# Storing the edge indices a second time, in the order in which a turn of gathers loads them

## The diff under test

A second DRAM array `src_by_turn` holds both lists of indices by turn, partition and chunk. It is written during the pass "values": in each of the 28 turns SyncE issues two copies from DRAM to DRAM, one for each list, of 14 KB each. The layers and the convolutions load `idx` from it, with one piece of 112 bytes for each partition; the scores load as before, in pieces of 16 bytes. The first layer waits for the copies.

```diff
--- before.py
+++ after.py
@@ -73,6 +73,7 @@
 
 
         src_d = dram("src_padded", (2, EP), i32)
+        idx_d = dram("src_by_turn", (2, CHUNKS // RING, P, RING * J), i32)
         attr_d = dram("edge_attr_padded", (EP, ED))
         dst_d = dram("dst_padded", (EP,))
         steps_d = dram("step_table_rows", (2 * P,), i32)
@@ -272,6 +273,7 @@
         batches_moved = sem("batches_moved")
         sort_reloaded = sem("sort_reloaded")
         idx_loaded = [sem("idx_loaded0"), sem("idx_loaded1")]
+        idx_laid = sem("idx_laid")
         rows_landed = [sem(f"rows_landed{r}") for r in range(RING)]
         gates_landed = [sem(f"gates_landed{r}") for r in range(RING)]
         values_landed = [sem(f"values_landed{r}") for r in range(RING)]
@@ -587,6 +589,12 @@
                 sp.load(regs, free_at[0:1, ds(first, count)])
                 return [sp.snap(r, donate=True) & 255 for r in regs], regs
 
+            def lay_idx(turn):
+
+                for n in range(2):
+                    sp.dma_start(idx_d[n:n + 1, ds(turn, 1)].rearrange("t g p (c j) -> (t g p) c j", j=J),
+                                 idx_by_turn[n:n + 1, ds(turn, 1)].rearrange("t g p c j -> (t g p) c j")).then_inc(idx_laid, 16)
+
             def chunk_pass(k, kind, read_sem, read_base, table=0, also=None):
 
 
@@ -595,8 +603,13 @@
                 gates_before = (k - L1_PASS) * TURNS
 
                 def load_idx(turn, half):
-                    sp.dma_start(idx[:, half, :, :], idx_by_turn[ds(table, 1), ds(turn, 1)].rearrange("t g p c j -> p (t g c) j"))\
-                        .then_inc(idx_loaded[half], 16)
+                    if kind == "scores":
+                        sp.dma_start(idx[:, half, :, :], idx_by_turn[ds(table, 1), ds(turn, 1)].rearrange("t g p c j -> p (t g c) j"))\
+                            .then_inc(idx_loaded[half], 16)
+                    else:
+                        sp.dma_start(idx[:, half, :, :].rearrange("p c j -> p (c j)"),
+                                     idx_d[ds(table, 1), ds(turn, 1)].rearrange("t g p e -> (t g p) e"))\
+                            .then_inc(idx_loaded[half], 16)
 
                 def fill(c, r):
 
@@ -627,6 +640,8 @@
                     back = r >= SPILL_LAG
                     spill(turn * RING + (r - SPILL_LAG), (r - SPILL_LAG) % RING, turn if back else turn - 1)
 
+                if kind == "edges":
+                    sp.wait_ge(idx_laid, 16 * 2 * TURNS)
                 if gathers:
                     load_idx(0, 0)
                 if kind in ("edges", "rows"):
@@ -646,6 +661,8 @@
                         spill(r - SPILL_LAG, r - SPILL_LAG, 0)
                 if also is not None:
                     also()
+                if kind == "values":
+                    lay_idx(0)
 
                 def make_turn(turn, half, more=True):
 
@@ -666,6 +683,8 @@
                             if r == 1 and early:
                                 wait_alone(sp, "sp", score_added, freed[0])
                                 store_scores(turn - 2)
+                    if kind == "values":
+                        lay_idx(turn)
                     if gathers and more:
                         load_idx(turn + 1, 1 - half)
                     for reg in regs:
```

## The program it belongs to

```python
def _L0_gnn_ref(h, src, dst, Wk, bk, Wq, bq, Wv, bv, Wa, ba, rel_att, rel_msg, rel_pri, skip):
    ...
    score = jnp.einsum('ehd,ehd->eh', q[dst], k[src]) * rel_pri / SQRT_DK
    ...                                    # softmax over the edges of a node
    m = v[src] * attn[:, :, None]
    t = jax.ops.segment_sum(m, dst, num_segments=N).reshape(N, DIM)
    ...
def _L1_gnn_ref(x, edge_attr, We, be, W1, b1, W2, b2, gamma, beta, edge_index):
    ...
    for l in range(L):                     # L = 4
        msg = jax.nn.relu(x[src] + ea)
        agg = jax.ops.segment_sum(msg, dst, num_segments=n)
        ...
def _gcn_conv(x, row, col, norm, W, b, n_nodes):      # twice
    h = x @ W
    msg = h[row] * norm[:, None]
    out = jax.ops.segment_sum(msg, col, num_segments=n_nodes)
    return out + b
def _L3_gnn_ref(x, edge_index, W, W_self):
    messages = jnp.take(x, src, axis=0) @ W
    aggr_out = jax.ops.segment_sum(messages, tgt, num_segments=x.shape[0])
    return aggr_out + x @ W_self
```

## Where the time went without the edit

| what | value |
|---|---|
| time, median of 3 runs | 8966.95 us (8957.97 to 8971.15) |
| profiled execution: time, span | 8970.58 us, 8968.8 us |
| GpSimd (POOL) busy | 6385.8 us, 71% of the span |
| TensorE (PE) busy, mean granted clock | 5620.8 us, 63%; 0.756 |
| VectorE (DVE), ScalarE (ACT) busy | 3036.9 us, 1221.7 us |
| DMA packets; of these under 512 B | 948126; 414507 |
| moved through DMA | 946.53 MB, mean 106 GB/s |
| scores, softmax, values | to about 1150 us, 1240 us, 1720 us |
| layers, convolutions | 1720 to about 5950 us, from there to the end |

### Its profile

One profiled execution on the slowest core, in us unless ns is written; L12 is line 12 of the kernel. 1 busy time (PEld: TensorE's weight loads), 2 busy tenths in 40 slices (PEclk: granted clock), 3 DMA queues, 4 the chain that ended last, 5 costly groups with the idle time before them and its releaser, 6 DMA issues.

```text
span 8968.8 us, 146930 instructions
## 1 busy us (share of the span) xinstructions
PE 5620.8 (63%) x23750; PEld 3959.1 (44%) x23751; DVE 3036.9 (34%) x7227; ACT 1221.7 (14%) x2511; POOL 6385.8 (71%) x6737
## 2 busy tenths in 40 slices
PE   4667637677886778767786677744445444544455
PEld 2444436444453445444454444433444334433445
DVE  4445565312342233312243234422223123332222
ACT  2111036411121111111111111100000000000000
POOL 4777745477776777677776777757776777767776
PEclk8677679889998889988998898955555555555555
DMA  7999844333333333333333333311221122211221
GB/s 203 269 273 283 239 137 118 97 103 103 107 107 93 105 104 107 95 105 102 105 107 97 102 101 105 104 47 53 56 55 53 53 54 56 55 50 53 56 57 53
DMA packets 948126, 946.53 MB, mean 106 GB/s; under 512 B 414507, under 2 KB 681958, under 8 KB 947556
## 3 DMA queue, kind: packets, MB, share of 16 engines
q0 software_dynamic: 213248, 462.82, 18.5%
q1 hardware_dynamic: 626384, 393.18, 15.9%
q10 hardware_dynamic: 108436, 89.99, 3.1%
HBM read 799.72 MB, written 152.12 MB: 106 GB/s over the span
## 4 chain that ended last, share of the span: by engine, by line
POOL 35%; issue 27%; DMA 25%; PE 7%; DVE 3%; POOLq 1%; SPq 1%; DVEq 0%; ACT 0%; ACTq 0%
POOL rows L794 29%; DMA rows<-node_rows,idx 21%; POOL sums L794 5%; PE ps_big L1028 3%; DMA sums<-kv_rows,idx 2%; PE ps_seg L949 2%; DMA rows<-value_rows_by_edge 1%; POOLq L352 1%; PE ps_big L949 1%; POOL rows L823 0%; PE ps_mm L973 0%; PE ps_big L878 0%; PE ps_t L961 0%; SPq L610 0%; PE ps_t L1016 0%
## 5 line engine op out<-in xcount | busy, mean ns | idle before, releaser
L794 POOL DMA_INDIRECT rows<-node_rows,idx x5488 | 5351.2, 975 | 1910.2 <-issue 1420.0
L1543 DVE SCALAR_TENSOR_TENSOR onehots<-iota_f,win_base,dst_ch 128x512 f32<-128x512 f32 x1722 | 1295.4, 752 | 4976.8 <-PE ps_seg L949 4789.5
L949 PE MATMUL ps_seg<-rows,onehots 128*128 x6864 | 1536.8, 398 | 1701.9 <-POOLq L785 1509.4
L949 PEld LDWEIGHTS ps_seg<-rows,onehots 128*128 128x128 f32 x6864 | 1344.9, 292 | 1886.2 <-issue 1881.5
L1028 PE MATMUL ps_big<-q_res,ident 128*128 (+1 forms) x1960 | 1161.1, 677 | 878.5 <-POOLq L785 854.5
L949 PEld LDWEIGHTS ps_seg<-onehots 128*128 128x128 f32 x7840 | 1127.0, 207 | 734.5 <-issue 515.4
L949 PE MATMUL ps_seg<-onehots 128*128 128x128 f32 x7840 | 1121.7, 290 | 184.8 <-DVE sums L1563 184.7
L1028 PE MATMUL ps_big<-rows,ident 128*128 (+1 forms) x1960 | 1124.1, 659 | 0.0
L1250 ACT ACTIVATE onehots<-ps_big 128x512 f32<-128x512 f32 x980 | 585.3, 597 | 3372.1 <-PE ps_big L1028 3369.9
L794 POOL DMA_INDIRECT sums<-kv_rows,idx x784 | 771.0, 983 | 249.0 <-issue 220.3
L1028 PEld LDWEIGHTS ps_big<-q_res,ident 128*128 128x128 f32 x1960 | 324.1, 207 | 971.9 <-issue 965.8
(11 more groups left out here) (205 smaller groups left out, 2509.9 us busy)
## 6 DMA issues: line engine op xcount, KB each, us to landing
q_res<-gates_by_edge SPq DMA_DIRECT2D x784, 256.0 KB
rows<-node_rows,idx POOLq DMA_INDIRECT x5488
rows<-dst_padded SPq DMA_DIRECT2D x196, 256.0 KB, 5.1
value_rows_by_edge<-sums SPq DMA_DIRECT2D x196, 256.0 KB, 4.8
gates_by_edge<-gate ACTq DMA_DIRECT2D x196, 256.0 KB
rows<-value_rows_by_edge SPq DMA_DIRECT2D x196, 256.0 KB, 3.1
node_rows<-h_res ACTq DMA_DIRECT2D x49, 448.0 KB
sums<-kv_rows,idx POOLq DMA_INDIRECT x784
```

The source lines that it names most:

```text
L794: pool.indirect_dma_start(target[:, r, j, :], None, table, bass.IndirectOffsetOnAxis(ap=idx[:, half, r, j:j + 1], axis=0)).then_inc(rows_l ...
L949: last = nc.tensor.matmul(banks[u % len(banks)][:, 0:width], onehots[:, u, j, :], rhs(j), start=j == 0, stop=j == J - 1)
L1543: V.scalar_tensor_tensor(onehots[:, u, :, :], of_window_.rearrange("p (a n) -> p a n", a=1).to_broadcast([P, J, P]), win_base[:, ds(w, 1)] ...
```

## Measured

The kernel needs nearly the same time, 0.46% more.

The changed kernel took 8998.01 us in the median (8994.68 to 9009.56), the kernel before on the same chip 8959.17 us: a ratio of 1.0046, 95% interval 1.0035 to 1.0057, some 40 us slower. The profiled execution spans 8993.3 us, 24.5 us more than the profiled one of before, which at 8970.58 us is one of the longest of its kernel.

A forecast was written before the change was run, and what follows sets the result against it. The prediction took GpSimd, not the index loads, to pace the gathers that bound the kernel where the new layout is read. It summed 8967 - 5 + 3 to about 8965 us, range 8940 to 8995.

The forecast's parts named there:

- the price of a copy: Values pass: 896 small pieces under 1 us besides latency, perhaps doubled by writing to DRAM; 2 to 4 us for a pair.
- The issue of a pair: Values pass: issuing the two copies of a turn was put at 0.8 us.
- The step on slack: Values pass: with turns of about 16 us and seven ring slots, delays mostly absorbed; 0 to 10 us allowed for the pass.
- The way to the slower side: Values pass: value loads queue behind copies, GpSimd starts late, 28 turns lose 2 us each, 9023 us; slower by over 0.2%: 0.20.
- The gain: Layers: if half of the 112 index loads cost gathers 0.1 to 0.2 us each, the new layout saves 5 to 10 us.
- The first layer's wait for the copies: Start of the first layer: its wait for the copies ends before its other waits.

## Looking back

### Why the prediction was wrong

It said 8965 us, within 8940 to 8995, no measurable difference; it came out at 8998 us, 0.46% slower than the 8959 us of the kernel before.

**The main cause.** The 56 reordering copies, 896 pieces of 16 bytes each from DRAM to DRAM, made the pass of the weighted sum 43 us longer: the layers began at 1762.1 us instead of 1718.9. Behind a pair of copies the DMA engines move little for about 7 us (in the turn looked at, 1 GB/s for 3 us, then 41 GB/s for 4 us, with 300 GB/s in the stretch ahead and 276 in the one behind), and the value load issued next lands 9 us later; over all value loads the median went from 3.1 to 6.4 us. With the copies alone, and the old loads everywhere, the kernel was as slow (ratio to the kernel before 1.0055). With the same bytes copied at the same places of the program in 16 pieces instead of 896 it was as fast as before (0.9997), though its layers still began 5.2 us later: the first pair stands ahead of the first refill of the ring, and its issue took SyncE over 18 us with either kind of copy. So about 38 of the 43 us are due to the small pieces, read from one execution of each (two executions with the same copies differed by 8.7 us there).

**The step that failed: the price of a copy.** The prediction took it from a load of 25088 pieces of 16 bytes into SBUF in 16.5 us, allowed a doubling for the write to DRAM, and came to 2 to 4 us for a pair and 0 to 10 us for the pass, of which its sum took 3; the pass came out 43 us longer. Both halves of that estimate hold by themselves. Loads of the same 896 pieces into SBUF landed in 2.9 us and stores of 896 pieces of 16 bytes from SBUF to DRAM left value loads at 3.7 us, at ratios of 1.0003 and 1.0002. The direct copy isn't the sum of the two: issued in the first layer a copy landed in 9.0 us in the median, against 2.4 us for one in 16 pieces in the values pass. Why it isn't stays open. It may be that the pieces go from DRAM to DRAM, or that they are written to neighbouring addresses, which the stores from SBUF were not. The issue of a pair was put too low as well, but matters less: 0.8 us in the prediction, 2.2 us in the turn looked at. A row of a load can't stand in for a direct copy in DRAM with small pieces. The Trainium skill, page "DMA: Bandwidth & Descriptors", section "Why small descriptors are slow (HBM only)", names a fixed overhead of some cycles for each packet and 32 bytes of metadata; loads and stores of 16 bytes would pay these as the copies do, and here they did not show the delay, so by these runs that rule doesn't explain the loss.

**The step on slack was half right.** The prediction reckoned with turns of 16 us and a ring of seven slots that absorbs the delay of one load in seven. In the second half of the pass this is so: turns of 18.3 us, and 2.5 us lost in 14 of them. In the first half it isn't: between chunks 14 and 49 a turn took 11.1 us before and between 49 and 98 14.1 us, the delay of some 6 us didn't fit, and 41 us were lost up to chunk 98. The average turn hid this.

TensorE waited more in the first half, and its clock fell. The stretch from 1250 to 1470 us, before and then after (us, busy time by engine, granted clock, DMA share, GB/s):

```profile
1250.00:1470.00 220.00, 154.29 (x1037) 134.33 (x1035) 97.28 (x241) 142.00 (x384) 134.83 (x223) 0.95 0.53 146
```

```profile
1250.00:1470.00 220.00, 142.29 (x855) 129.41 (x854) 77.91 (x188) 115.16 (x313) 110.95 (x187) 0.81 0.63 124
```

The mean granted clock went from 0.95 to 0.81 (1.00 is 2.4 GHz and 0.50 is 1.2 GHz), and a matmul took 166 ns in the mean instead of 149. The fall goes with the waits: while TensorE stood still from 1261 to 1276 us in the kernel after, its clock was 0.50. Whether it added to the 41 us, since with slower matmuls slots come free later, wasn't separated.

**The way to the slower side was the right one.** Value loads queued behind the copies, GpSimd started late on them: the prediction gave it 2 us for each of 28 turns and 9023 us in all, and what came was 9.9 us between chunks 7 and 14, 3.2 us for each of the next five turns, 1.9 us for each of the next seven, and 0.2 us for each of the last 14. All outcomes slower by over 0.2% had a chance of 0.20 together and should have had more, since nothing in the trace showed the price of such a copy.

**The gain was rightly held small.** It was put at 5 to 10 us, by shorter loads in the layers. (The prediction's 7261 us of gathers in 7250 us overshoots: the row holds the 34 us ahead of the first gather.) From the first to the last gather, in one execution of each, the kernels with 16-byte loads throughout took 7226.3 us (before), 7222.9 (with the copies alone) and 7213.7 (with small reads into SBUF in place of the copies); those with 112-byte loads 7207.7 (the change), 7197.2 (copies in 16 pieces), 7213.9 (reordered through SBUF) and 7227.9 (loaded in long pieces, stored in small ones). The means are 7221.0 and 7211.7, the spread within a kind is 13 to 31 us. A gain of up to some 10 us may be there; no run shows it apart from the spread. The kernel that reorders through SBUF has all of the new loads and none of the dear copies, and it is not measurably faster than before (0.9999, 0.9989 to 1.0008): in the layers and convolutions nothing ever waited for the index loads, issued a whole turn ahead, and 150528 pieces fewer buy next to nothing.

**The first layer's wait for the copies cost nothing, as predicted.** From the end of the last weighing to the first gather it took 34.1 us before and 33.8 us after.

### What to carry to other kernels

To reorder a small table in DRAM, pass it through SBUF: small pieces to load and long ones to store cost next to nothing here, while the direct copy in the same pieces cost 40 us. A copy that is "off the path" isn't free because its bytes are few; ask what stands behind it in the DMA engines, in every queue, and take the slack from the shortest turns, not from the mean of the pass. And before a load is given a better layout, look whether anyone waits for it.

### What the runs showed of the hardware

A copy from DRAM to DRAM in 16-byte pieces held up DMAs of another queue too. With the copies on SyncE's queue in a layer, GpSimd's gathers stood for 3.3 to 7.4 us behind each of 28 pairs and the layer took 154 us more from first to last gather. The page "DMA: Bandwidth & Descriptors" of the Trainium skill, section "Issuing engines are not separate DMA queues", says that DMAs issued from several engines run on the same 16 DMA engines and interleave; that they share them the trace bears out, but for those 7 us next to none of the interleaving is seen (6 GB/s in all).

The stall hardly shows in the DMA share of the profile. In the 3 us with 1 GB/s the share was 0.05, and over the first half of the pass it rose only from 0.53 to 0.63. A low share didn't mean there that the engines were free: loads had been issued and did not land. What holds them wasn't found: no run separates the way from DRAM to DRAM from small writes to neighbouring addresses, and whether pieces of 64 or 112 bytes do the same wasn't tried.
